# One edge block of every second tile fetched by SyncE, row by row, in place of a GpSimd gather

**Trace summary.** The page is one execution under the profiler, slowest core; times in us unless marked ns, Lnnn a source line. Parts: engine busy times, 40 slices in busy tenths (PEclk is TensorE's granted clock), DMA queues, the critical chain, the costliest instruction groups (busy, mean ns, idle before and its releaser), DMA issues.

```text
span 2262.1 us, 52981 instructions
## 1 busy us (share of the span) xinstructions
PE 1968.5 (87%) x18196; PEld 1624.3 (72%) x18196; DVE 1250.0 (55%) x4419; ACT 721.2 (32%) x1811; POOL 1663.8 (74%) x1750
## 2 busy tenths in 40 slices
PE   0369888888888889999989999998998999999997
PEld 0247666676666668878878787787887787787786
DVE  6666556546645655555554555564555455455543
ACT  4533223323322322332332333333333233233332
POOL 4677777777777777777777777777777777777771
PEclk9979999999989999999999999999999999999998
DMA  7655445444544444444444444444444444444441
GB/s 244 214 147 154 134 138 146 140 131 145 147 132 142 148 131 127 136 127 119 140 127 120 136 127 123 136 126 122 129 134 123 125 138 122 125 136 124 126 130 29
DMA packets 156393, 305.40 MB, mean 135 GB/s; under 512 B 37042, under 2 KB 99995, under 8 KB 155854
## 3 DMA queue, kind: packets, MB, share of 16 engines
q0 software_dynamic: 80912, 223.59, 34.8%
q1 hardware_dynamic: 73603, 78.44, 10.7%
q10 hardware_dynamic: 1630, 0.04, 0.0%
HBM read 270.00 MB, written 31.96 MB: 133 GB/s over the span
## 4 chain that ended last, share of the span: by engine, by line
PE 49%; POOL 23%; issue 10%; DVE 7%; DMA 7%; ACT 2%; POOLq 0%; DVEq 0%; ACTq 0%; SPq 0%
POOL ring L553 23%; PE bank L1455 13%; PE bank L1474 12%; PE bank L1477 6%; DMA ring<-table,idx_now 5%; PE bank L1469 3%; PE bank L1594 2%; PE bank L1573 2%; PE bank L1497 1%; PE bank L1589 1%; DVE hot L1085 1%; PE bank L1619 1%; PE bank L1608 1%; PE bank L1603 1%; PE bank L1616 1%
## 5 line engine op out<-in xcount | busy, mean ns | idle before, releaser
L553 POOL DMA_INDIRECT ring<-table,idx_now x1675 | 1614.4, 964 | 504.0 <-issue 459.5
L1455 PE MATMUL bank<-hot,ring 128*128 128x256 f16 (+10 forms) x9392 | 780.4, 236 | 135.7 <-DMA ring<-table,idx_now 100.3
L1455 PEld LDWEIGHTS bank<-hot,ring 128*128 128x128 f16 x9392 | 673.3, 99 | 210.7 <-DVE hot L1085 61.6
L1085 DVE TENSOR_SCALAR hot<-iota,key_now,hot_v 128x272 f16<-128x272 f16 (+8 forms) x1711 | 507.9, 350 | 18.8 <-PE bank L1455 3.0
L1474 PE MATMUL bank<-wr,s_hi 128*128 128x256 f16 x3136 | 369.0, 277 | 0.0
L1474 PEld LDWEIGHTS bank<-wr,s_hi 128*128 128x128 f16 x3136 | 313.4, 100 | 56.1 <-issue 9.0
L718 ACT ACTIVATE s_hi<-bank 128x512 f16<-128x512 f32 x392 | 212.1, 593 | 281.9 <-PE bank L1455 278.3
L1106 DVE SCALAR_TENSOR_TENSOR s_lo<-s_hi,bank 128x512 f16<-128x512 f16 x392 | 250.5, 679 | 37.8 <-ACT s_hi L718 37.7
L1477 PE MATMUL bank<-wr,s_lo 128*128 128x256 f16 x1568 | 187.2, 273 | 0.0
L1115 DVE SCALAR_TENSOR_TENSOR u_g<-bank,x_g 128x256 f32<-128x256 f32 x49 | 20.7, 422 | 290.1 <-PE bank L1477 284.5
L1477 PEld LDWEIGHTS bank<-wr,s_lo 128*128 128x128 f16 x1568 | 153.5, 98 | 17.7
(11 more groups left out here) (253 smaller groups left out, 2047.6 us busy)
## 6 DMA issues: line engine op xcount, KB each, us to landing
ring<-table,idx_now POOLq DMA_INDIRECT x1675
work<-table SPq DMA_DIRECT2D x49, 128.0 KB
xnt_d<-work SPq DMA_DIRECT2D x49, 128.0 KB
xnt_g<-xnt_d SPq DMA_DIRECT2D x49, 128.0 KB
q2nt_d<-work SPq DMA_DIRECT2D x49, 128.0 KB
work<-q2nt_d SPq DMA_DIRECT2D x49, 128.0 KB
x_g<-x SPq DMA_DIRECT2D x48, 128.0 KB
u_d<-u_g SPq DMA_DIRECT2D x48, 128.0 KB
```

Source lines behind the costliest of these rows:

```text
L553: pool.indirect_dma_start(ring[:, b, :], None, own, bass.IndirectOffsetOnAxis(ap=idx_now[:, parity, b:b + 1], axis=0), oob_is_err=False)\
L1085: dve.tensor_scalar(hot[:, b % OH, 0:w], iota16[:, lo * R:hi * R], key_now[:, b:b + 1], hot_v[:, b % BLOCKS:b % BLOCKS + 1], ALU.is_equal, ...
L1455: last = mm(banks[2 * (q % 2) + h][:, (l - q * BANK_N) * R:(r - q * BANK_N) * R], ring[:, b, part * D + h * P:part * D + (h + 1) * P], hot ...
```

**Timings so far.**

- time, median of 3 (lowest, highest): 2261.09 us (2260.83, 2264.26)
- profiled execution's span: 2262.1 us
- TensorE matmul busy: 1968.5 us (87%)
- GpSimd busy: 1663.8 us (74%)
- VectorE busy: 1250.0 us (55%)
- ScalarE busy: 721.2 us (32%)
- gathers (line 553): 1675, 1614.4 us, mean 964 ns
- idle time of GpSimd before gathers: 504.0 us, 459.5 of it issue

**Reference program.**

```python
xn = layernorm(x)                                # (6250, 256)
xw = einsum('nd,rdh->nrh', xn, W_rel)            # 16 relations
agg = segment_sum(xw[src, edge_type], dst)
gnn = relu(agg + xn @ W_self + bias)
mix = attention over nodes with k2, q2, v (all normalized squares) @ W_out + b_out
x = x + gnn + mix
x = x + ffn(layernorm(x))                        # shared MLP + top 2 of 4 experts
```

**Modification.** ScalarE stores the source numbers of block 16 of every tile in a DRAM list, `sp_idx`. In tiles 18, 20, ... 48 GpSimd leaves block 16 out. SyncE loads its 128 rows instead: in eight parts of 16 rows, each part reads 16 numbers from the list into registers and issues 16 DMAs of one row of 1 KB into `sp_rows`, a buffer of its own. The parts stand between SyncE's other loads and stores, spread over about two tiles; part 0 waits until TensorE has used the block of two tiles earlier. TensorE waits for the 128 rows at block 16 and reads them from `sp_rows`. The counts of the shared semaphore are adapted, and `bias_left` is dropped, its values written over `bias_row`, as that frees room.

```diff
+SP_B = 16
+SP_ROWS = 16
+SP_FIRST = L1 // 4
+def by_sp(t, b):
+    return b == SP_B and t % 2 == 0 and t > L1
...
@@ sync
+            def row_loads(t, part):
+                first = part * SP_ROWS
+                listed = sp_idx[bass.ds(t, 1), first:first + SP_ROWS]
+                _, own = nc.values_load_multi_w_load_instructions(
+                    listed, engines=[mybir.EngineType.SP],
...
+                if part == 0 and not (isinstance(t, int) and t == L1 + 1):
+                    sp.wait_ge(s["blocks_used"], (t - 2) * TB + SP_B + 1)
+                for r in range(SP_ROWS):
+                    sp.dma_start(sp_rows[first + r:first + r + 1, :], table[bass.ds(own[r], 1), :])\
+                      .then_inc(s[f"sp_got{part % 2}"], 16)
+
             def sp_g_and_p(j):
                 t, p = 2 * j + L1, PS * j
+                last = isinstance(j, int) and j == J2 - 1
                 g_load(t, T)
+                row_loads(t + 1, 4)
                 p_load(p + 1, t)
+                row_loads(t + 1, 5)
                 p_store(p)
+                row_loads(t + 1, 6)
                 g_store(t)
+                row_loads(t + 1, 7)
                 g_load(t + 1, T)
                 p_load(p + 2, t + 1)
                 p_store(p + 1)
+                if not last:
+                    row_loads(t + 3, 0)
                 p_load(p + 3, t + 1)
+                if not last:
+                    row_loads(t + 3, 1)
                 p_store(p + 2)
-                if not isinstance(j, int) or j < J2 - 1:
+                if not last:
+                    row_loads(t + 3, 2)
                     g_store(t + 1)
+                    row_loads(t + 3, 3)
+
+            sp.wait_ge(s["sp_listed"], 16)
+            for part in range(4):
+                row_loads(L1 + 1, part)
             p_load(0, L1)
...
@@ gpsimd
-                    if b == SHARED and place > 0 or in_tail(t, b):
+                    if b == SHARED and place > 0 or in_tail(t, b) or b == SP_B and late and place % 2:
                         continue
                     pool.indirect_dma_start(ring[:, b, :], None, own,
...
@@ scalar
             act.activation(srcf_g, src_g, ACT.Copy).then_inc(s["srcf_ready"], 1)
+            act.dma_start(sp_idx, src_g[0:T, SP_B * P:(SP_B + 1) * P]).then_inc(s["sp_listed"], 16)
...
             act.wait_ge(s["turned_k"], 5)
+            act.wait_ge(s["sp_listed"], 16)
...
@@ tensor, agg
                 pe.wait_ge(s["hot_ready"], t * TB + b + 1)
+                rows = ring[:, b, :]
+                if late and place % 2 and b == SP_B:
+                    times = 2 * four - 2 * SP_FIRST + (place + 1) // 2
+                    for half in range(2):
+                        pe.wait_ge(s[f"sp_got{half}"], times * (P // 2 * 16))
+                    rows = sp_rows
```

More of the change, by code:

```diff
@@ L86, in in_tail, with shared_got @@
     return isinstance(t, int) and t == T - 1 and b >= TAIL_TB
-def shared_got(four, place):
-    return four * (16 * (4 * RB - 3)) + 16 * (RB if place < 0 else 2 * RB + (RB - 1) * place)
+SP_B = 16
[3 more added lines that the diff above has]
+    return b == SP_B and t % 2 == 0 and t > L1
+def shared_got(four, place, late=False):
+    counts = [RB] + [RB * (t % 4 == 1) + (RB - 1) * (t % 4 != 1) - by_sp(t, SP_B) for t in range(1, T)]
+    base = SP_FIRST if late else 0
+    of_four = sum(counts[1 + 4 * base:5 + 4 * base])
+    first = sum(counts[:1 + 4 * base]) + sum(counts[1 + 4 * base:2 + 4 * base + place])
+    return four * (16 * of_four) + 16 * (first - base * of_four)
 def reach(b):
@@ L151, in build @@
         typ_p = nc.dram_tensor("typ_p", (EPAD,), I32).ap()
+        sp_idx = nc.dram_tensor("sp_idx", (T, P), I32).ap()
         ident = sb("ident", [P, P])
@@ L175, in build @@
         bias_row = sb("bias_row", [1, BIAS])
-        bias_left = sb("bias_left", [1, BIAS])
         bias_part = sb("bias_part", [1, 3, BIAS], F16)
@@ L190, in build @@
         ring = sb("ring", [P, TB, 2 * D], F16)
+        sp_rows = sb("sp_rows", [P, 2 * D], F16)
         hot = sb("hot", [P, OH, WMAX], F16)
@@ L279, in build @@
             p_xtc p_log p_h1s p_h1e p_h1 p_max p_exp p_gmax p_exp2 p_w5 p_wt p_wtc p_wb p_l2 p_h2 p_h2g p_l3
-            p_out out_done dve_c dve_c2 dve_p dve_m""".split()
+            p_out out_done dve_c dve_c2 dve_p dve_m sp_listed sp_got0 sp_got1""".split()
         s = {n: sem(n) for n in names}
@@ L458, in _ @@
             sp.wait_ge(s["m_q_out"], T * 16)
+            def row_loads(t, part):
[3 more added lines that the diff above has]
+                    listed, engines=[mybir.EngineType.SP],
+                    skip_runtime_bounds_check_because="a source is a node, and the DMA checks its bounds")
+                if part == 0 and not (isinstance(t, int) and t == L1 + 1):
[3 more added lines that the diff above has]
+                      .then_inc(s[f"sp_got{part % 2}"], 16)
             def sp_g_and_p(j):
                 t, p = 2 * j + L1, PS * j
+                last = isinstance(j, int) and j == J2 - 1
                 g_load(t, T)
+                row_loads(t + 1, 4)
                 p_load(p + 1, t)
+                row_loads(t + 1, 5)
                 p_store(p)
+                row_loads(t + 1, 6)
                 g_store(t)
+                row_loads(t + 1, 7)
                 g_load(t + 1, T)
@@ L532, in indices, with gather @@
                     .then_inc(s["idx_ready"], 1)
-            def gather(t, parity, own, four=0, place=-1):
+            def gather(t, parity, own, four=0, place=-1, late=False):
                 pool.wait_ge(s["idx_ready"], t + 7)
@@ L541, in gather @@
                                 if r == SHARED // RB:
-                                    pool.wait_ge(got[r], shared_got(four, place - 1))
+                                    pool.wait_ge(got[r], shared_got(four, place - 1, late))
                                 else:
@@ L560, in gather_all @@
                 gather(0, 0, own)
-                with pool.Fori(0, T // 4 - 1) as k:
+                with pool.Fori(0, SP_FIRST) as k:
                     for place in range(4):
                         gather(4 * k + (1 + place), 1 - place % 2, own, k, place)
+                with pool.Fori(SP_FIRST, T // 4 - 1) as k:
+                    for place in range(4):
+                        gather(4 * k + (1 + place), 1 - place % 2, own, k, place, True)
                 for place in range(4):
-                    gather(T - 4 + place, 1 - place % 2, own, T // 4 - 1, place)
+                    gather(T - 4 + place, 1 - place % 2, own, T // 4 - 1, place, True)
             pool.wait_ge(s["flag_ready"], 1)
@@ L1052, in weights_dve @@
                 elif step == REL_LOADS + H + 2:
-                    link(dve.tensor_tensor(bias_left[0:1, :], bias_row[0:1, :], bias_part[0:1, 0, :], ALU.subtract))
-                    link(dve.tensor_copy(bias_part[0:1, 1, :], bias_left[0:1, :]))
-                    link(dve.tensor_tensor(bias_part[0:1, 2, :], bias_left[0:1, :], bias_part[0:1, 1, :],
+                    link(dve.tensor_tensor(bias_row[0:1, :], bias_row[0:1, :], bias_part[0:1, 0, :], ALU.subtract))
+                    link(dve.tensor_copy(bias_part[0:1, 1, :], bias_row[0:1, :]))
+                    link(dve.tensor_tensor(bias_part[0:1, 2, :], bias_row[0:1, :], bias_part[0:1, 1, :],
                                            ALU.subtract))
@@ L1431, in weights_pe, with agg @@
                     pe.wait_ge(s["w16_lo"], 2)
-            def agg(t, b, four, place):
+            def agg(t, b, four, place, late=False):
                 lo, hi = WIN[b]
@@ L1440, in agg @@
                 elif b == SHARED // RB * RB:
-                    pe.wait_ge(got[b // RB], shared_got(four, place))
+                    pe.wait_ge(got[b // RB], shared_got(four, place, late))
                 elif b % RB == 0:
@@ L1455, in agg @@
                             last = mm(banks[2 * (q % 2) + h][:, (l - q * BANK_N) * R:(r - q * BANK_N) * R],
-                                      ring[:, b, part * D + h * P:part * D + (h + 1) * P],
+                                      rows[:, part * D + h * P:part * D + (h + 1) * P],
                                       hot[:, b % OH, (l - lo) * R:(r - lo) * R],
@@ L1626, in g_and_p @@
                     slot = half * TB + b
-                    agg(t, b, four, place)
+                    agg(t, b, four, place, True)
                     for k, a in enumerate(at[slot // PSLOT] if slot < PS * PSLOT else ()):
```

**Predicted.** The prediction took GpSimd's gathers to bound the second half, with SyncE's row loads expected to fit. 2261 us less 15 us, three quarters of the 20.1 us for 16 gathers, gave 2246 us; range 2238 to 2325 us.

**Outcome.** The kernel now needs 14.8% more time.

With the change the kernel takes 2596.84 us (median of four runs, 2591.94 to 2608.22) against 2261.95 us before: 335 us more, a ratio of 1.148 (95% interval 1.1464 to 1.1500). The forecast was 2246 us.

The account below looks back on a forecast made before the run.

Parts of the forecast that it names:

- What bounds the kernel: Second half: GpSimd sets the pace, one gather every 1.26 us; 16 gathers fewer take away 20.1 us of GpSimd.
- three quarters: Second half: TensorE has 5 to 7% idle, but not all its waits shrink, so 15 us of 20.1 us gained.
- the size of a part: SyncE's row loads: 4.8 to 8.8 us plus address fetch, expected 7 to 9 us, against 9.7 us of room.
- a budget in place of an order: SyncE, per pair of tiles: eight parts must fit in 86.1 - 8.3 = 77.8 us, 9.7 us each.
- tight: SyncE's order: parts fit, but tightly, beside the post stage's loads that stand behind a part; no separate size given.
- Its own rival: SyncE doesn't fit: part 10.3 us, pair 90.7 us, 4.6 us more in 16 pairs, about 2335 us; slower: chance 0.37.
- The start: At the start: the small additions, one store and one wait on ScalarE, are off the path; no size given.

**Why the prediction was wrong.**

**What bounds the kernel, right.** The forecast said that GpSimd sets the pace of the second half with a gather every 1.26 us, and that 16 gathers fewer are 20.1 us of it. With the gathers left out and nothing put in their place the kernel took 2244.83 us against 2265.2 us, 20.4 us less. The forecast had counted only three quarters, 15 us. That discount was not needed: TensorE still waited 54.9 us for gathers in that kernel, so it kept up with GpSimd.

**The main cause.** SyncE works in a fixed order, and one part, that is 16 row loads with the fetch of their addresses, holds it for about 10.3 us. Three times in each pair of tiles one or two such parts stand in front of the loads of a post tile's input, and at two of them TensorE waits for it. TensorE, too, has a fixed order and stops at the first matmul of that post tile: 341.1 us in 32 waits, against 2.8 us before, in a kernel that became 335 us slower. The stall then comes back to SyncE, which waits for results that TensorE makes late, so 14 pairs in the middle last 106.4 us in the mean though SyncE's own work is 90.9 us of it. Moving the post tiles' loads ahead of the row loads, with nothing else changed, gave 2412.49 us (timed once) in place of 2596.84.

**The step that failed first: the size of a part.** The forecast gave 16 row loads with the fetch of their addresses 7 to 9 us and expected a fit. That was a guess over a gap, as the fetch had no row. The fetch measured 3.6 us with its register work: 1.23 us for the address of the list, then 2.00 us for 16 numbers. The Trainium skill, page "Runtime: NRT & Kernel Launch", section "Instruction fetch mechanics", puts such a load at about 200 ns for each register; here it is 2.00 us / 16 = 125 ns, and the measured figure is the one that counts. The issue, put between 4.8 and 8.8 us, was 6.6 us. Together 10.3 us for a part against the 9.7 us that the pair had room for. Reading the 16 addresses only once made a part 5.1 to 5.6 us and the kernel 2357.43 us (timed once).

**The step that failed second: a budget in place of an order.** The forecast compared SyncE's total with the length of a pair and only named the loads behind the parts as "tight". Its own rival, in which SyncE does not fit, had a part at 10.3 us and the pair's work at 90.7 us, close to what was measured, and still gave 2335 us, 262 us too little, for the same reason. The 10.3 us was luck: it was 8.8 us of issue and 1.5 us of fetch, and no run shows the 1.5 us; they measured 6.6 and 3.6. The range ended at 2325 us, below even this rival's time. Two runs separate the two things. With the addresses read once SyncE had some 52 us of work in 86 us, plenty of room, and the kernel still took 2357.43 us, because one or two parts of 5 us, and at one of the two places the jump back of the loop, still stood before these loads. With the loads moved ahead but the full work kept, a pair took 95.4 us in the mean and the kernel 2412.49 us, because now SyncE was full. Only both together, loads ahead and addresses read once, gave 2248.96 us against 2265.31 us. The trace of before hinted at the order's price: the store of `u_d` is followed by the post load 1.7 us later, and a part puts some 10 us more in between.

**The start was overlooked.** Four parts stand before the very first post load, and TensorE waited 36.1 us there, once. How much of that the kernel lost is not shown: with the loads ahead and the addresses read once it still waited 20.8 us there, and that kernel was only 4.1 us above the one without row loads.

**The jump back of the loop was overlooked too.** At each of 13 jumps to the start of its loop SyncE stood idle for 2.6 to 3.2 us, 37.5 us in all, in front of a load that TensorE then waited for. The kernel before has no such idle time, and neither has the one with the loads ahead and the addresses read once, which issues as many transfers. Its cause is open.

**A second loss that was not counted.** With TensorE idle for a fifth of the time its granted clock fell from 0.98 to 0.87 in a pair (the full 1.00 is the level of 2.4 GHz, the lower level is 1.2 GHz), and as many matmuls took 85.9 us in place of 80.7. Over the kernel that is 56.9 us of busy time, nearly balanced by 62.5 us of waits for gathers that vanished.

**What was no cause.** The 2048 transfers of 1 KB did not slow the others noticeably: with as many of them in place, but SyncE's time freed, the kernel was 4.1 us above the one without any. That kernel read the same 16 rows over and over; in the kernel with the change itself a post load let TensorE go on 3.06 and 2.27 us after its issue, against 3.28 us for the first post load before the change. With one transfer for each 16 rows and all addresses still fetched it took 2249.45 us, so the fetch alone, 3.6 us a part, was bearable where the part had no more than that.

**What remains open.** The 341.1 us of waits split into 36.1 us at the start, about 155 us in the 13 waits behind two parts and the jump back (11.0 to 12.1 us each), and about 150 us in 18 others of 7.0 to 9.3 us, most of them behind a single part. What each of these places would give back alone is open, as they were not mended one at a time.

**What to carry to other kernels.**

When work is moved to an engine that only issues transfers, write down its order with durations, not just its sum, and ask for each item what stands behind it and which engine needs that next. A "free" queue engine that sits in a loop with TensorE has as slack only the gap between its event and the next use of what it loads, here about 2 us by an estimate from one place: the load came 10.1 us later after the store ahead of it (11.8 against 1.7 us) and TensorE waited 8.2 us for it. Where a cost has no row, as the read of addresses into registers had not, a range for the time must reach as far as the sum does with that cost at two or three times the guess.

**What the runs showed of the hardware that was not expected.**

- Reading 16 numbers from DRAM into SyncE's registers took 2.00 us, and 1.23 us more went ahead of it for the list's own address where the tile number is a register (112 of 128 times). The Trainium skill, page "Runtime: NRT & Kernel Launch", section "The ~15µs preamble/postamble breakdown", calls 1.3 us one round trip to HBM for a few words; the 1.23 us agree with it.
- A one-row transfer with its address in a register cost SyncE 0.41 us, of which the DMA instruction was 0.23 us, less than the 0.33 to 0.38 us of the 128 KB transfers. With the same 16 addresses kept in registers it was 5.05 / 16 = 0.32 us.
- 2048 such transfers, beside the gathers, had next to no price for the rest: the kernel that issued as many of them, always of the same 16 rows, with SyncE's time freed was 4.1 us (0.2%) above the one that issued none.
- SyncE stood idle for 2.6 to 3.2 us at each jump back of its loop (13 times, 37.5 us) in the kernel with the change, for 2.5 to 2.7 us with the loads moved ahead and for 3.0 to 3.3 us with the addresses read once. In the kernel before, and with both edits together, it did not.
